# Routing both feed-forward layers of a two-layer kernel in two phases of tokens, results kept in slot order

## The chip, the cores and the metric

The kernel runs on one core of a Trainium2 chip. Such a core has five engines that run side by side and meet only at semaphores: TensorE (PE, matmuls and transposes into PSUM), VectorE (DVE), ScalarE (ACT), GpSimd (POOL) and SyncE (SP, which here only issues DMAs). Sixteen DMA engines move data between DRAM and the on-chip SBUF. The metric is device time in microseconds (us), the median of three executions; lower is better.

## What is computed

Eight images of 256 x 256 pixels are rebuilt by a three-level Haar transform with learned weights, 32 text rows are appended to each, and the 288 x 8 = 2,304 rows of 256 values (tokens) pass two layers, each an attention and a mixture-of-experts feed-forward network (FFN). Only the two FFNs are touched. Cut to them:

```python
# first layer: 8 experts, top 2 of the better of two groups of four, plus one shared expert
scores = sigmoid(x @ router_weight.T)
# choice by scores + correction_bias inside the better group -> topk_idx (2 of 8)
topk_w = scores[topk_idx] / (their sum + 1e-20)
routed = sum over the two chosen e of topk_w[e] * (silu(x @ w_gate[e]) * (x @ w_up[e])) @ w_down[e]
h = h + routed + shared(x)

# second layer: top 2 of 8 by sigmoid(x @ gate_w.T + lb_bias), shared expert of twice the width
wmean[e] = mean over the tokens that chose e of their normalised weight
h = h + sum over the two chosen e of wmean[e] * mlp_e(x) + shared(x)
```

An expert has a gate and an up matrix of 256 x 128 and a down matrix of 128 x 256. Every float32 product is made of three matmuls on high and low halves (`split3`).

## The kernel before

The 2,304 tokens lie as 18 tiles of 128 partitions, in six groups of three tiles (384 tokens, `NG`, `GT`, `GW`). The stages follow one another: transform (0 to 42 us), first attention (to 127), preparation of the first FFN (layer norm, transposes, high and low halves `xTh`, `xTl`, router logits; to 146), first FFN (to 320), preparation of the second attention (to 337), second attention (to 588), preparation of the second FFN (to 609), second FFN and output.

**First FFN, dense (`experts`).** All nine experts run over all six groups: 54 units of 12 gate and up matmuls over 384 columns and 9 down matmuls over 256. ACT takes silu and the high half, DVE multiplies, takes the low half and adds the weighted result to `h` (L1455; the weights `cmb` are zero for experts not chosen). Six shared units come first; between them DVE works out the choice (`choose_groups`, `compare`, `count`, `chosen`, `weigh`). The sums of squares for the next layer norm are taken while the loop runs.

**Second FFN, routed (`shared_experts`, `chosen_experts`).** Twelve shared units run first. Between them DVE gives every token and each of its two chosen experts a place in a DRAM table `slots` (`sides`, `running`, `places`, `tile_table`); the table holds 48 tiles of 128 rows, each tile of one expert. POOL scatters the rows with 36 indirect DMAs (L641) of 264 columns, the last eight of which carry the token's number. Then 24 pairs of tiles follow, spread over three steps in flight: SP loads a pair (`xg`, L528), PE transposes it (L1873), multiplies by gate and up (L1634 to L1636), transposes the product (L1889) and multiplies by down; ACT and DVE take halves and alternate in writing the weighted result (`yb`). POOL adds each tile to the output with an accumulating indirect DMA (L651), 48 in all. `h` with the shared experts' part has been written to the output before. PE reads each tile's expert number into registers.

**What sets the order** is the order in which each engine's code is written; nothing is rescheduled. The queues of SP and POOL are strictly in order, so a wait in either holds all behind it.

Of the kernel before, what the change touches and what calls it, by code (L numbers as in the profile page):

```python
# [11 lines left out]
ds = bass.ds  # L12
# [22 lines left out]
NSHARED = {0: NG, 1: 2 * NG}  # L35
STAGE = {"c": 0, "e": NG, "p": 2 * NG}
U1 = NG * 9

LAG = 2
# [22 lines left out]
CL = 7  # L62
SLOT = 24
NTILE = 2 * SLOT
NPAIR = NTILE // 2
RW = 264
NXG = 4
NYR = 6
PADJ = 16
ROW_N = 5  # L70
SRT = (NT, CL * CL, 2 * CL, SLOT, NE, NE)
# [33 lines left out]
def build(nc, A, out):  # L105
# [43 lines left out]
    rwh = [keep(f"rwh{x}", [P, KC, NE], F32R) for x in range(2)]  # L149
    rwl = [keep(f"rwl{x}", [P, KC, NE], F32R) for x in range(2)]  # L150
    cmb = keep("cmb", [P, NT, 10])
    lt = keep("lt", [P, P])
    srt = keep("srt", [P, sum(SRT)])
    tokid = keep("tokid", [P, NT, RW - D], I32)
# [86 lines left out]
    fk = [R1 + 3 * FW]  # L241
    xnc = seq("xnc", [P, 2, GT, D], cur=fk)
    sc = seq("sc", [P, NT, NE], cur=fk)
    sv = seq("sv", [P, NT, NE], cur=fk)
    ra = seq("ra", [P, NT, NE, NE], cur=fk)
    t1 = seq("t1", [P, NT, NE], cur=fk)
    t2 = seq("t2", [P, NT, NE], cur=fk)
    t3 = seq("t3", [P, NT, NE], cur=fk)
    tot = seq("tot", [P, 2 * NE], cur=fk)
    ftmp = fk[0]  # L250
    hk = [fk[0]]
    sg = seq("sg", [P, 2, GW], cur=hk)
    aa = seq("aa", [P, 2, GW], cur=hk)
    ah = seq("ah", [P, 2, GW], F32R, cur=hk)
    al = seq("al", [P, 2, GW], F32R, cur=hk)


# [21 lines left out]
    ak = [max(k1[0], o[0], wk[0], hk[0])]  # L279
    recb = at("recb", [P, NGQ, POS], F32, ak[0])  # L280
    a1raw = seq("a1raw", [P, KC, 3 * P], cur=ak)
    lgT = seq("lgT", [NE, 2, GW], cur=ak)
    assert ak[0] - 4 * NGQ * POS >= max(k1[0], o[0], wk[0], hk[0])
    xnp = at("xnp", [P, 2, GT, D], F32, ak[0])
# [4 lines left out]

    rk = [R1 + 3 * FW]  # L290
    xaug = seq("xaug", [P, NT, RW], cur=rk)
    rsc = seq("rsc", [P, NT, NE], cur=rk)
    r1 = seq("r1", [P, NT, NE], cur=rk)
    r2 = seq("r2", [P, NT, NE], cur=rk)
    r3 = seq("r3", [P, NT, NE], cur=rk)
    rsv = seq("rsv", [P, NT, NE], cur=rk)
    rtot = seq("rtot", [P, 2 * NE], cur=rk)
    side = seq("side", [P, 2, 1 + NT, CL], cur=rk)
    run0 = seq("run0", [P, 2, PADJ + NT, CL], cur=rk)
    run1 = seq("run1", [P, 2, PADJ + NT, CL], cur=rk)  # L300
    place = seq("place", [P, 2, NT, CL], cur=rk)
    more = seq("more", [P, 2 * CL, NT], cur=rk)
    ntile = seq("ntile", [P, 2, CL], cur=rk)
    below = seq("below", [P, 2, CL, CL], cur=rk)
    first = seq("first", [P, 2, CL], cur=rk)
    rbase = seq("rbase", [P, 2, CL], cur=rk)
    pos = seq("pos", [P, 2, NT], cur=rk)
    posI = seq("posI", [P, 2, NT], I32, cur=rk)
    passed = seq("passed", [P, 2, SLOT, CL - 1], cur=rk)
    tile_e = seq("tile_e", [P, 2, SLOT], cur=rk)  # L310
    tile_i = seq("tile_i", [P, 2, SLOT], I32, cur=rk)
    which = seq("which", [P, NTILE, NE], cur=rk)
# [12 lines left out]
    ar = seq("ar", [P, 2, 2, P], cur=wr)
    ahr = seq("ahr", [P, 2, 2, P], F32R, cur=wr)
# [2016 lines left out]
```

## Time and profile before

| | us |
|---|---|
| median of 3 executions | 778.22 |
| lowest, highest | 777.83, 781.39 |
| profiled execution, its own time | 781.39 |
| its span | 779.6 |
| PE busy | 688.0 (88%) |
| DVE, ACT, POOL busy | 513.2, 327.9, 242.1 |
| mean granted PE clock, as a share of full | 0.954 |

The profile is one execution. Its page gives busy time by engine, the span in 40 slices, the chain that ended last and the costliest groups of instructions; the trace behind it can be read by stretch, by engine in order of time, by line, by wait and by DMA. In a row in order of time the first number is the start and the second the length; in brackets stands the idle time ahead of it on its engine and who ended it. PEclk 1.00 is 2.4 GHz, 0.50 is 1.2 GHz. Matmuls overlap, so a stage's time on PE is read from first to last start.

### The profile page before, as it was taken

The numbers are of one execution on the slowest core, as the hardware profiler recorded it, in microseconds if no ns is written. First come the engines' busy times: TensorE is split into PE (matmuls) and PEld (weight loads), VectorE is DVE, ScalarE is ACT, GpSimd is POOL, SyncE is SP. The second block draws the span as 40 slices with busy tenths as digits, with TensorE's granted clock in tenths as the row PEclk, the third lists the DMA queues.
The fourth block names the chain that finished last, engine by engine and source line by source line (L and its number), as shares of the span: only waits on it lengthen the run. The fifth ranks groups of instructions, "written<-read, shape, count | busy, mean of one in ns | idle before, by whom it ended". The sixth has DMA issues, their size and how long they took to land.

```text
span 779.6 us, 13456 instructions
## 1 busy us (share of the span) xinstructions
PE 688.0 (88%) x4604; PEld 535.0 (69%) x4604; DVE 513.2 (66%) x1114; ACT 327.9 (42%) x599; POOL 242.1 (31%) x207
## 2 busy tenths in 40 slices
PE   5889996999999999999999999999998877888930
PEld 4569993799999999875544444434475777788830
DVE  7976767597777777847666666646778575455520
ACT  1234453533333333323677677656543322344420
POOL 0125652000000000044012533212262037788785
PEclk9999995999999999999999999969999999899975
DMA  8780000000000000046455466600230025788664
GB/s 321 288 292 1 1 1 0 2 1 1 1 0 0 0 0 0 1 116 139 62 107 101 96 103 97 106 13 17 63 154 0 1 83 180 235 152 151 106 74 54
DMA packets 37372, 60.81 MB, mean 78 GB/s; under 512 B 8284, under 2 KB 31484, under 8 KB 36680
## 3 DMA queue, kind: packets, MB, share of 16 engines
q1 hardware_dynamic: 23880, 46.30, 21.9%
q0 software_dynamic: 8640, 11.16, 8.4%
q10 hardware_dynamic: 4800, 2.66, 2.0%
q8 instruction: 32, 0.52, 0.3%
q14 instruction: 20, 0.16, 0.1%
HBM read 38.96 MB, written 27.60 MB: 85 GB/s over the span
## 4 chain that ended last, share of the span: by engine, by line
PE 70%; DVE 15%; issue 5%; ACT 3%; DMA 3%; POOL 3%; POOLq 0%; SPq 0%; DVEq 0%; ACTq 0%
PE PS L1634 14%; PE PS L1636 12%; PE PS L1635 12%; PE PS L2018 8%; PE PS L1993 5%; PE PS L2002 5%; PE PS L2026 3%; POOL out_tokens L651 2%; PE PS L2109 2%; DVE MX L1542 1%; PE PS L1873 1%; DVE stats L1083 1%; PE PS L1642 1%; PE PS L1732 1%; DVE xn L1092 1%
## 5 line engine op out<-in xcount | busy, mean ns | idle before, releaser
L1542 DVE TENSOR_REDUCE MX<-PS 128x2 f32<-128x576 f32 x144 | 108.5, 755 | 62.5 <-PE PS L2002 61.5
L884 ACT ACTIVATE PR<-PS 96x768 f32<-96x768 f32 x144 | 115.9, 807 | 59.4 <-PE PS L1993 57.2
L651 POOL DMA_INDIRECT out_tokens<-yb,ids x48 | 74.3, 1548 | 17.7 <-issue 13.4
L1634 PE MATMUL PS<-xTh,W0h 128*128 (+1 forms) x216 | 73.1, 338 | 0.3 <-DVE aa L1435 0.3
L1636 PE MATMUL PS<-xTl,W0h 128*128 (+1 forms) x216 | 72.7, 337 | 0.0
L1635 PE MATMUL PS<-xTh,W0l 128*128 (+1 forms) x216 | 72.7, 337 | 0.0
L1455 DVE SCALAR_TENSOR_TENSOR h<-PS,cmb,h 128x256 f32 (+1 forms) x162 | 68.4, 478 | 5.1 <-issue 1.2
L2018 PE MATMUL PS<-PR,VA 128*32 128x288 f32 x768 | 69.0, 435 | 0.6 <-ACT yr L918 0.6
L581 POOL MEMSET neg<- 2x576 f32 x1 | 0.6, 569 | 198.6 <-DVE h L1455 198.6
L2002 PE MATMUL PS<-KS,QS 48*128 48x288 f32 x288 | 54.9, 377 | 7.3 <-DVE MX L1542 7.1
L1993 PE MATMUL PS<-QS,KS 50*96 50x384 f32 x288 | 60.8, 420 | 0.4 <-DVE MX L1542 0.4
L1993 PEld LDWEIGHTS PS<-QS,KS 50*96 50x96 f32 x288 | 23.5, 160 | 50.2 <-ACT PR L884 26.5
L823 ACT ACTIVATE sg<-PS 128x384 f32<-128x384 f32 x54 | 26.4, 489 | 67.3 <-PE PS L1636 67.2
L1435 DVE TENSOR_TENSOR aa<-sg,PS 128x384 f32<-128x384 f32 x54 | 29.9, 553 | 35.8 <-ACT sg L823 35.7
L591 POOL TENSOR_TENSOR ql<-qf,qh 128x288 fp32r<-128x288 f32 x24 | 19.0, 798 | 110.3 <-ACT qh L855 110.2
L641 POOL DMA_INDIRECT slots<-xaug,posI x36 | 35.9, 997 | 55.5 <-issue 54.9
L827 ACT ACTIVATE ah<-aa 128x384 fp32r<-128x384 f32 x54 | 28.4, 526 | 46.4 <-DVE aa L1435 46.4
L2002 PEld LDWEIGHTS PS<-KS,QS 48*128 48x128 f32 x288 | 28.2, 191 | 27.1 <-DVE MX L1542 13.4
L1634 PE MATMUL PS<-W0h,ah 128*128 128x256 f32 x162 | 45.6, 281 | 0.9 <-DVE al L1440 0.9
L1636 PE MATMUL PS<-W0l,ah 128*128 128x256 f32 x162 | 45.8, 283 | 0.0
L1635 PE MATMUL PS<-W0h,al 128*128 128x256 f32 x162 | 45.6, 282 | 0.0
L1634 PEld LDWEIGHTS PS<-xTh,W0h 128*128 128x128 f32 x216 | 40.5, 188 | 0.6 <-DVE aa L1435 0.5
(319 smaller groups left out, 1757.1 us busy)
## 6 DMA issues: line engine op xcount, KB each, us to landing
slots<-in_pads SPq DMA_DIRECT2D x2, 3168.0 KB, 17.7
xg<-slots SPq DMA_DIRECT2D x24, 264.0 KB, 3.4
QS<-scrH SPq DMA_DIRECT2D x28, 144.0 KB, 4.5
W1raw<-in_w SPq DMA_DIRECT2D x2, 1920.0 KB, 9.3
W0raw<-in_w SPq DMA_DIRECT2D x1, 3456.0 KB, 11.4
scrH<-qh SPq DMA_DIRECT2D x8, 432.0 KB, 2.5
scrL<-ql SPq DMA_DIRECT2D x8, 432.0 KB, 2.7
wD<-in_wD SPq DMA_DIRECT2D x1, 2304.0 KB, 11.7
```

The source lines that it names most:

```text
L641: pool.indirect_dma_start(slots[:, :], row_at(ap=posI[:, c, j:j + 1], axis=0), xaug[:, j, :], None, bounds_check=NTILE * P - 1, oob_is_err ...
L651: pool.indirect_dma_start(out[:, :], row_at(ap=ids[:, q, a:a + 1], axis=0), yb[:, q % NYR, a, :], None, bounds_check=TOK + SLOT * P - 1, o ...
L884: A_(PR[0:KT, ca:cb + 1:cb - ca, :], PS[0:KT, b:b + 2, 0:CW], ACT.Exp).then_inc(s["e_exp"], 1)
L1435: V.tensor_tensor(aa[:, b], sg[:, b], PS[:, 2 + b, 0:GW], ALU.mult).then_inc(s["u_mul"], 1)
L1455: ins = V.scalar_tensor_tensor(out=hj, in0=PS[:, b + t // 2, (t % 2) * D:(t % 2) * D + D], scalar=cmb[:, ds(g * GT + t, 1), e:e + 1].squee ...
L1542: V.tensor_reduce(MX[:, hf, z:z + NSH // 2 + 1:NSH // 2], PS[:, b:b + 2, 0:POS], AX_X, ALU.max).then_inc(s["e_mx"], 1)
L1634: M(out_, wh, xh, start=(start and c == 0), stop=False)
L1635: M(out_, wl, xh, start=False, stop=False)
L1636: ins = M(out_, wh, xl, start=False, stop=(stop and c == n - 1))
L1993: ins = M(PS[0:KT, 2 * (U % 2) + a, 0:CW], KS[i % NQB][r, g * POS + kt * KT:g * POS + kt * KT + KT], QS[i % NQB][r, g * HQ + cc * CW:g * H ...
L2002: ins = M(PS[:, bank + a, 0:POS], QS[i % NQB][r, c * P:c * P + P], KS[i % NQB][r, g * POS:g * POS + POS], start=True, stop=True, tile_posi ...
L2018: ins = M(PS[32 * hh:32 * hh + 32, 6, 0:POS], VA[i % 2][:, kt, Y_G[n], :], PR[:, c0:c0 + 3, :].rearrange("p c w -> p (c w)")[:, hh * POS:h ...
```

## The change

Both FFNs now use one path: shared experts first, then 25 pairs of tiles each.

- **Two phases of tokens.** Phase 0 holds the first two groups (6 tiles of tokens, 19 table tiles), phase 1 the other four (12 tiles, 31 table tiles): 50 table tiles, 25 pairs. Each phase gets its own logits sum, choice, places and scatters. Ranks come from matmuls with a strictly lower triangular matrix and with ones (`rank`, 7 and 13 of them) in place of the running sums on DVE.
- **First FFN.** The 48 dense expert units are gone; the six shared ones stay. POOL scatters 36 tiles of rows before the image attention and gathers 36.
- **Results in slot order.** A pair's result is written unweighted to a DRAM table `results` by SP, at the place that its rows had in `slots`. When all pairs of a phase are written, POOL gathers each token tile's two result rows with two indirect DMAs (`gb`), and DVE adds both to `h` with the token's two weights (`combine`). The accumulating scatters to the output, the token numbers and the weights by tile are gone; the output is written from `h` at the very end.
- **Overlap.** The six token tiles of phase 0 are combined in steps 15 to 20 of the pairs (`COMBINE`), all twelve of phase 1 behind the last pair. In the first layer the next layer norm, transposes and halves follow group by group.
- Router logits are twelve matmuls with 16 or 8 columns per group straight into token order, in place of six wide ones, a copy and three transposes.

```diff
-NSHARED = {0: NG, 1: 2 * NG}
-SLOT = 24
-NTILE = 2 * SLOT
-RW = 264
+HALVES = (1, 2)
+PHG = (2, 4)
+NPH = len(PHG)
+J0 = [GT * sum(PHG[:n]) for n in range(NPH)]
+NJ = [GT * n for n in PHG]
+PTL = [2 * n + NE - 1 for n in NJ]
+T0 = [sum(PTL[:n]) for n in range(NPH)]
+NPAIR = (sum(PTL) + 1) // 2
+NTILE = 2 * NPAIR
+NXG = 4
+NYR = 4
+NGB = 6
+AHEAD = 7
+RANK_N = (3, 4)
...
+COMBINE = [15, 16, 17, 18, 19, 20] + [NPAIR + 2] * 12
...
+            def pair_in(q):
+                for n in range(phase_of(2 * q), phase_of(2 * q + 1) + 1):
+                    if n not in landed:
+                        sp.wait_ge(s[f"r_s{n}"], 16 * 2 * NJ[n] * (L + 1))
...
+            def pair_out(q):
+                sp.wait_ge(s[f"r_ye{q % 2}"], uses(L, 2, q % 2) + q // 2 + 1)
+                sp.dma_start(results[2 * q * P:2 * (q + 1) * P, :].rearrange("(a p) c -> p a c", a=2), yb[L][:, q % NYR, :, :]).then_inc(s[f"d_y{q % NYR}"], 16)
+            for q in range(AHEAD):
+                pair_in(q)
+            for q in range(NPAIR):
+                pair_out(q)
+                if q + AHEAD < NPAIR:
+                    pair_in(q + AHEAD)
...
-                pool.indirect_dma_start(out[:, :], row_at(ap=ids[:, q, a:a + 1], axis=0), yb[:, q % NYR, a, :], None,
-                                        bounds_check=TOK + SLOT * P - 1, oob_is_err=True, compute_op=ALU.add).then_inc(s[f"r_y{q % NYR}"], 16)
...
+            for n in range(NPH):
+                pool.wait_ge(s["n_xn"], STAGE[FFN[L]] + sum(PHG[:n + 1]))
+                pool.wait_ge(s["f_pos"], NPH * L + n + 1)
+                for j in range(J0[n], J0[n] + NJ[n]):
+                    for c in range(2):
+                        pool.indirect_dma_start(slots[:, :], row_at(ap=posI[:, c, j:j + 1], axis=0), xaug[:, j, :], None,
+                                                bounds_check=NTILE * P - 1, oob_is_err=True).then_inc(s[f"r_s{n}"], 16)
+            for n in range(NPH):
+                last_pair = (T0[n] + PTL[n] - 1) // 2
+                for b in range(NYR):
+                    pool.wait_ge(s[f"d_y{b}"], 16 * (uses(L, NYR, b) + (last_pair - b) // NYR + 1))
+                for j in range(J0[n], J0[n] + NJ[n]):
+                    wait(pool, s["r_cmb"], NT * L + j - NGB + 1)
+                    for c in range(2):
+                        pool.indirect_dma_start(gb[L][:, j % NGB, c, :], None, results[:, :], row_at(ap=posI[:, c, j:j + 1], axis=0),
+                                                bounds_check=NTILE * P - 1, oob_is_err=True).then_inc(s[f"d_g{j % NGB}"], 16)
...
+        def combine(L, j):
+            dve.wait_ge(s[f"d_g{j % NGB}"], 32 * (L * (NT // NGB) + j // NGB + 1))
+            own(V.scalar_tensor_tensor(out=h[:, j, :], in0=gb[L][:, j % NGB, 0, :], scalar=wgt[:, 0, j:j + 1], in1=h[:, j, :], op0=ALU.mult, op1=ALU.add))
+            own.settle()
+            V.scalar_tensor_tensor(out=h[:, j, :], in0=gb[L][:, j % NGB, 1, :], scalar=wgt[:, 1, j:j + 1], in1=h[:, j, :], op0=ALU.mult, op1=ALU.add).then_inc(s["r_cmb"], 1)
...
+        for g in range(PHG[0], NG):
+            for j in range(g * GT, g * GT + GT):
+                if COMBINE[j] >= NPAIR + 2:
+                    combine_stats(j)
+            own.settle()
+            moments(g * GT, GT)
+            low("e", g - 2, g % 2 * 2)
+            invert(g * GT, GT)
+            images_rows(g)
...
+        def rank(part, R):
+            for ph in PARTS[part]:
+                a, n = J0[ph] + ph, NJ[ph]
+                r = R[ph]
+                M(r, lt[:, :], sel[:, a:a + n + 1, :], start=True, stop=False)
+                for j in range(n):
+                    M(r[:, j + 1:n + 1, :], ones[:, :], sel[:, a + j:a + j + 1, :].broadcast_to([P, n - j, NE]), start=False, stop=(j == n - 1))
...
-        prep("c", xnc, 2, 0)
+        prep(0, lambda g: 2 + g % 2 * 2)
         pe.wait_ge(s["w_split0"], NG)
-        experts(0)
+        shared_experts(0)
+        chosen_experts(0)
         rows_for_images()
```

POOL's queue from the end of the first attention to the start of the second, before (`neg`, `MX`, `ql`, `VA` belong to the second attention):

```order
L574 COMPARE_AND_BRANCH
L578 TENSOR_TENSOR a1l<-a1raw,a1h 128x768
L581 MEMSET neg_166 2x576
L582 MEMSET MX 128x256
L591 TENSOR_TENSOR ql<-qf_153,qh 128x288 x3
```

and now:

```order
L587 COMPARE_AND_BRANCH
L591 TENSOR_TENSOR a1l<-a1raw,a1h 128x768
L602 DMA slots<-xaug,posI 6400x256 x36
L611 DMA gb_188<-results,posI 128x256 x36
L618 MEMSET neg_150 2x576
L619 MEMSET MX 128x256
```

36 scatters and 36 gathers now stand between the two attentions, ahead of everything that POOL does for the second.

DVE in the first FFN behind the low half (`al`) of the fourth shared unit (`ra` holds comparisons, `aa` is the next unit's product, `h<-PS` an accumulation), before:

```order
L1440 TENSOR_TENSOR al<-aa,ah 128x384
L1235 TENSOR_REDUCE t_136<-ra 128x144
L1237 TENSOR_SCALAR t_137<-t_136 128x144
L1435 TENSOR_TENSOR aa<-sg,PS 128x384
L1455 SCALAR_TENSOR_TENSOR h<-PS,cmb,h 128x256 x3
```

and now, from the middle of the second phase's `places` on (`q` and `ranks` hold ranks, `posI` the places, `tile_i` the expert of each table tile):

```order
L1253 TENSOR_SCALAR rbase<-first 128x8
L1255 TENSOR_TENSOR q_159<-ranks,rbase 128x96
L1257 TENSOR_TENSOR q_159<-q_159,sel 128x96
L1259 TENSOR_REDUCE qmx<-q_159 128x12
L1260 TENSOR_REDUCE qsm<-q_159 128x12
L1262 TENSOR_SCALAR posI<-qmx 128x12
L1263 SCALAR_TENSOR_TENSOR posI<-qsm,qmx 128x12
L1270 TENSOR_TENSOR passed<-srt,first 128x217
L1272 TENSOR_REDUCE tile_e<-passed 128x31
L1274 CAST tile_i<-tile_e 128x31
L1325 TENSOR_TENSOR aa_191<-sg_190,PS 128x384
L1336 TENSOR_TENSOR h<-PS,h 128x768
```

Two operations between a low half and the next product have become fourteen; the first four of them (`more`, `ntile`, `below`, `first`) stand ahead of these rows.

## Rows read from the trace of the kernel before

**Rows 1.** The page: span, PE's and POOL's totals and the 40 slices of POOL.
```profile
span 779.6 us, 13456 instructions
...
PE 688.0 (88%) x4604; PEld 535.0 (69%) x4604; DVE 513.2 (66%) x1114; ACT 327.9 (42%) x599; POOL 242.1 (31%) x207
...
POOL 0125652000000000044012533212262037788785
```

**Rows 2.** The page, part 4: the chain that ended last, by engine.
```profile
PE 70%; DVE 15%; issue 5%; ACT 3%; DMA 3%; POOL 3%; POOLq 0%; SPq 0%; DVEq 0%; ACTq 0%
```

**Rows 3.** Busy us by stretch (from:to, length, each engine, PEclk, DMA share, GB/s).
```profile
180.00:300.00 120.00, 120.00 (x795) 120.00 (x794) 90.71 (x202) 38.28 (x76) 0.00 (x0) 1.00 0.00 0
...
662.00:668.00 6.00, 4.49 (x19) 3.90 (x20) 2.26 (x5) 1.20 (x2) 4.68 (x5) 0.50 0.93 303
...
680.00:700.00 20.00, 17.86 (x143) 16.46 (x141) 11.45 (x30) 9.50 (x24) 16.53 (x11) 1.00 0.83 162
```

**Rows 4.** PE in order of time (start, us): dense stage's ends, first projection behind it.
```profile
146.24 0.44 PE L1634 MATMUL PS<-xTh,W0h 128*128 128x384 f32 x1
...
319.77 0.28 PE L1636 MATMUL PS<-W0l,ah 128*128 128x256 f32 x1
...
337.32 0.37 PE L1634 MATMUL PS<-xTh,a1h 128*128 128x288 f32 x1 [0.37 <-issue]
```

**Rows 5.** PE in order of time: first pair, two later pairs, end of last.
```profile
665.53 0.57 PE L1634 MATMUL PS<-W1h,xsh 128*128 x1 [1.12 <-DVE xsl L1394]
...
676.30 0.38 PE L1634 MATMUL PS<-W1h,xsh 128*128 x1
...
679.43 0.38 PE L1634 MATMUL PS<-W1h,xsh 128*128 x1
...
748.09 0.28 PE L1636 MATMUL PS<-W1l,ahr 128*128 x1
```

**Rows 6.** POOL's indirect DMAs by line (ns min/median/max), and two in time.
```profile
L641 POOL DMA_INDIRECT slots<-xaug,posI x36: 978/982/1199, 634.5 to 680.1; - x36
...
DMA to landing us min/median/max: 2.4/2.8/5.4
...
L651 POOL DMA_INDIRECT out_tokens<-yb,ids x48: 1544/1548/1585, 681.4 to 771.6; - x48
...
DMA to landing us min/median/max: 3.5/3.8/5.1
...
634.55 1.17 POOL L641 DMA_INDIRECT slots<-xaug,posI  x1 [44.88 <-issue]
...
771.61 1.54 POOL L651 DMA_INDIRECT out_tokens<-yb,ids  x1 [0.31 <-issue]
```

**Rows 7.** DVE in order of time: routing work between units of both FFNs.
```profile
151.62 0.30 DVE L1199 TENSOR_TENSOR sv<-sc,cb 128x144 f32<-128x144 f32 x1
...
153.61 0.31 DVE L1220 TENSOR_TENSOR sv<-sv,t 128x144 f32<-128x144 f32 x1
...
630.08 0.42 DVE L1308 TENSOR_TENSOR more<-PS,srt 128x252 f32<-128x252 f32 x1 [1.00 <-PE PS L1636]
...
633.35 0.18 DVE L1327 TENSOR_SCALAR posI<-pos 128x36 int32<-128x36 f32 x1
...
634.77 0.55 DVE L1350 TENSOR_TENSOR al<-aa,ah 128x384 fp32r<-128x384 f32 x1
```

**Rows 8.** Who PE waited for, 608 to 662 us (total, times, longest).
```profile
PE PS L1634 <- DVE al L1350: 9.1, 6, 3.2
```

**Rows 9.** DMA issues (KB each, median us from issue to landing).
```profile
xg<-slots SPq DMA_DIRECT2D x24, 264.0 KB, 3.4
...
scrH<-qh SPq DMA_DIRECT2D x8, 432.0 KB, 2.5
```

**Rows 10.** DVE in order of time: last accumulation of the first FFN.
```profile
323.33 1.26 DVE L1455 SCALAR_TENSOR_TENSOR h<-PS,cmb,h 128x256 f32<-128x256 f32 x3
```

**Rows 11.** ACT in order of time: one of the last results.
```profile
749.44 0.84 ACT L804 ACTIVATE yb<-PS,tile_w 128x256 f32<-128x256 f32 x2 [2.72 <-DMA out_tokens<-yb,ids]
```

More of the change, by code:

```diff
@@ L388, in img, with phase_of, uses @@
         return t.rearrange("p (j c) -> p j c", j=NT)[:, :, ds(i * RG, RG)]
+    def phase_of(tile):
+        return max(n for n in range(NPH) if tile >= T0[n])
+    def uses(L, ring, n):
+        return L * ((NPAIR - n + ring - 1) // ring)
     def stack_in(eng, i, a):
@@ L1241, in chosen, with places @@
+        def places(ph, before):
+            z, nj = slice(J0[ph], J0[ph] + NJ[ph]), NJ[ph]
+            own(V.tensor_tensor(more[:, :, 0:nj], before[:, nj, :].unsqueeze(2).broadcast_to([P, NE, nj]), srt_part(0)[:, 0:nj].unsqueeze(1).broadcast_to([P, NE, nj]), ALU.is_gt))
             own.settle()
-            own(V.tensor_tensor(part[:, :, :], sel[:, :, :], score[:, :, :], ALU.mult))
+            own(V.tensor_reduce(ntile[:, :], more[:, :, 0:nj], AX_X, ALU.add))
             own.settle()
-            own(V.tensor_reduce(scratch[:, :, 0:1].squeeze(2), part[:, :, :], AX_X, ALU.add))
@@ new lines, in shared_experts @@
+            after = [J0[ph] - CUT + ph - 1 for ph in PARTS[1]]
+            for n in range(nf * NG):
+                if n == 0:
+                    dve.wait_ge(s["u_gu"], UB[L] + 1)
+                    places(0, early)
+                if n == RANK_N[L]:
+                    dve.wait_ge(s["u_gu"], UB[L] + n + 1)
+                    own(V.tensor_copy(ranks[:, :, :], PS[:, 2 + n % 2, GW:GW + (NT - CUT + len(PARTS[1])) * NE].rearrange("p (j e) -> p j e", e=NE)))
+                if L == 1 and n == SUM_N:
+                    dve.wait_ge(s["u_gu"], UB[L] + n + 1)
@@ new lines, in shared_experts @@
+                    select(1)
+                if n == RANK_N[L]:
+                    own.settle()
+                    for ph, a in zip(PARTS[1], after):
+                        places(ph, ranks[:, a:a + NJ[ph] + 1, :])
+                        tile_table(ph)
+                if n == RANK_N[L] + 1:
+                    shares((1e-20, 1e-8)[L])
+                    if L == 0:
+                        weights(t1[:, :, :])
+                if L == 1 and n == RANK_N[L] + 2:
+                    totals()
@@ L1498, in ahead @@
-        def ahead(c, buf):
-            invert(0, REST)
-            xn_(c, 0, buf[:, 0])
-            xn_(c, 1, buf[:, 1])
-        ahead("c", xnc)
+                for j in range(NT):
+                    if COMBINE[j] == i:
+                        (combine_stats if L == 0 else lambda j: combine(1, j))(j)
+        invert(0, REST)
+        xn_("c", 0, xaug[:, 0:GT])
+        xn_("c", 1, xaug[:, GT:2 * GT])
         l0(NG, True, False, False)
@@ L1616, in _ @@
         ready_rows(1)
-        for g in range(NG):
-            low("p", g, 2 * (g % 3))
-            if g + 2 < NG:
-                ready_rows(g + 2)
-        bias_logits()
-        shared_experts()
-        chosen_experts()
+        prep(1, lambda g: 2 * (g % 3))
+        shared_experts(1)
+        chosen_experts(1)
+        for j in range(NT):
+            if COMBINE[j] >= NPAIR + 2:
+                combine(1, j)
     @block.tensor
```

899 lines of the change are left out of this document (367 added, 532 removed).

## The prediction

> **What bounds the kernel now.** I read the page first, then the chain of waits, then stretches of time, then single engines. The page gives a span of 779.6 us, TensorE (PE) busy for 88% of it, and GpSimd (POOL) busy mostly in the last fifth, with nothing between slices 8 and 17, where the first FFN runs [rows 1]. The chain that ended last lies 70% on PE [rows 2]. In 180 to 300 us PE is busy for all of 120 us at the full granted clock (1.00 of 2.4 GHz): the dense FFN is bound by matmuls and by nothing else; in the routed stage PE is busy 17.86 of 20 us, at the same clock, with POOL at 16.53; between the two FFN parts of the second layer the clock was granted at 0.50 [rows 3]. From the first dense matmul (146.24) to the end of the last (320.05) are 173.8 us, 54 units of 3.2; the image attention's first projection starts at 337.32 [rows 4]. The second FFN's 24 pairs of tiles run from 665.53 to 748.37: 82.8 us, one pair per 3.13 in the steady part (676.30 to 679.43) [rows 5]. Behind them only POOL works: its last accumulating scatter starts at 771.61, 1.85 after the one before, lands some 3.8 later, and the span ends [rows 6]. So two things can be gained (dense matmuls in the first FFN, the scatter backlog at the end) and the question is what replaces them.
>
> **The first FFN, from its first matmul to the first projection (now 191.1 us).**
> The change keeps 6 shared units of the 54 and runs 25 pairs. In matmuls alone it is 48 units x 3.2 = 153.6 against 25 x 3.2 = 80. The rest is serial work that has no cover.
> - Start: DVE now chooses the first six tiles' experts before and behind its last low half. Eleven small operations took 2.3 us for 18 tiles [rows 7]; for six I take 1.9, and 1 more for 72 narrow logit matmuls in place of 36 wide ones: **+2.8** (0 to 5).
> - Shared stage: six units of PE work are 19 us, but DVE must place all tokens within them. My count of its work: first places 2.4 and table 0.8, groups for 12 tiles 2.1, comparisons 1.9, selection 1.2, copy 0.3, second places 2.6 and table 1.1, shares 2.0, weights 1.1, together 15.5 (the places of before took 3.5, 630.08 to 633.53, for two sides of 18 tiles [rows 7]). Around it stand, for each of six units, about 2.0 for the product, ScalarE's copy and the low half, 0.9 for the accumulation, 4.2 until the first unit is ready, 4.6 while DVE waits for the second rank matmuls and the up half, and 4 from the last low half to the first pair. In a row: 15.5 + 6 x 2.9 + 4.2 + 4.6 + 1.3 = **43** to the first pair. The second layer's shared stage shows the pattern in a milder form: PE waited 9.1 us for DVE's low half there in six stalls [rows 8]. Bounds: 34 (19 of PE and DVE's 15 laid end to end) and 52 (all of PE's 19 at half clock and half of it uncovered).
> - Scatters: first positions at 6.6 us into the stage, 12 scatters at 1.28 each (0.98 and a gap of 0.30 [rows 6]) end at 23. Second positions at 28, 24 scatters end at 60 and land at 61.5. Pair 9 is the first that needs them, and PE transposes it at about 70; a load takes 3.4 [rows 9]. Both are hidden, the second by 5 us.
> - Pairs: 82.8 + one more at 3.25 = **86.1**. DVE gains two h updates and a bn_stats per step in steps 15 to 20 (1.4 us beside about 1.9 in a step of 3.2); it still fits, to within 1.
> - Tail: all 24 gathers of the second phase wait until the last pair's result is in DRAM. Evacuation 1.2 us, write 2.4 (scrH, larger, took 2.5 [rows 9]), start 0.5, then 23 x 1.28 = 29.5 to the last gather's start, 2.8 until it lands, 1.6 for combining and statistics: **38**. A gather is not in this trace. The nearest row is the plain scatter, the same 128 descriptors of about the same size, 0.98; the accumulating one, 1.55, is the upper bound, and 0.85 the lower, since rows shrink from 1,056 to 1,024 bytes and nothing argues for more. I take 0.98.
> - Behind the last tile: moments, low half, normalise, transpose, two halves: **6.8**, against 14 from the last accumulation now (323.33 [rows 10]), since the earlier groups go under the gathers.
> Sum 2.8 + 43 + 86.1 + 38 + 6.8 = 176.7, that is 14.4 less than 191.1. PE has been nearly idle for 40 us by then, and after a shorter idle the clock stood at 0.50 for 6 us [rows 3]; eight projections of 0.8 us start at that level: +2.5. The first FFN gives **-11.9**.
>
> **The second FFN and the end.** The routing work of DVE comes to about the same sum (16.8 before, 16.5 now), but first positions exist some 20 us earlier, so the first pair no longer waits for its load (1.5 gained). One pair more costs 3.3. The tail: before, 31.2 us from the last matmul to the end of the span. Now: evacuation 1.2 (0.84 the operation itself [rows 11]), write 2.4, start 0.5, 29.5, landing 2.8, combine 1.1, the last group's output 2.9, and 3.5 of end as now: 43.9, so 12.7 more. What ends last before is a backlog of 13 scatters; what ends last now is 24 gathers that could not start earlier. -1.5 + 3.3 + 12.7 = **+14.5**.
>
> **A rule on the way.** POOL's first scatter took 1.17 (634.55), with the low half `al` (634.77, two SBUF inputs) beside it; the median is 0.98 and the longest 1.20 [rows 6, 7]. During the gathers DVE now runs two h updates with two SBUF inputs per tile. I add 1 us per tail, **+2**. If every gather met one, the bound is 48 x 0.2 = 10. The Trainium skill (GPSIMD Engine Reference, Key points) says that GpSimd shares its SBUF interfaces with VectorE and contends with two-input instructions; by that rule the sum would go to the bound, +8 more, while most scatters here ran at 0.98 with such work about.
>
> **Sum.** -11.9 + 14.5 + 2 = +4.6. Against the profiled execution's 781.4 (span 779.6 and 1.8 around it) that is 786.0. That execution was the slowest of three, 3.2 above the median of 778.22; so the forecast is 778.22 + 4.6 = **782.8**.
>
> **Rivals.**
> - *Faster: the routing work is absorbed.* If DVE's work in the six shared units overlaps PE as it does now and the stage takes its lower bound of 34 instead of 43, 9 us go: 773.8; with gathers at 0.85 another 6: 768. For: now each dense unit keeps PE's 3.2 with DVE's routing between. Against: there are three times as many units behind which it hides, and the stalls of [rows 8]. It decides below a stage of 35 us.
> - *Dear gather.* If reading by index costs what accumulating does, 46 x 0.57 = 26 more: 809; halfway 796. For: a different direction and no row. Against: same count of descriptors.
> - *Clock and late scatters.* If PE spends the shared stage and the first pairs at 0.50 (12 us of extra time over 30 us of work, half covered) and pair 9 waits for its scatters: +8 to 12, 793. For: PE would be busy under half of that stage. Against: its chain is DVE's.
> - The forecast's own case is uncertain by 7 from its parts: 776 to 790.
>
> **Chances.** Forecast's case 0.48 (within 0.5% 0.22, slower 0.23, faster 0.03), absorbed 0.25 (faster 0.23, same 0.02), dear gather 0.13, clock or late scatters 0.14 (0.02 of it same). A measurement of this kernel can tell 0.5%, 3.9 us, from no change. Faster 0.26, same 0.26, slower 0.48. The range must take in the absorbed case down to 767 and the halfway price of a gather: 767 to 804.
>
> **What would show it.** In the changed profile: the first pair's gate matmul 42 to 46 us behind the first shared one; 25 pairs in 86; a gather in POOL's line at about 980 ns with gaps of 0.3; 24 of them in a row with PE empty, twice; first projection near 325; the span's last 40 us holding only gathers. Wrong would be: gathers at another price, pair 9 waiting for its load, a shared stage near 34 or over 50, or combining on DVE that lags behind the gathers.

## The result, and where the time went

The changed kernel took 781.69 us (median of 20 executions, 776.71 to 788.84), the kernel before 778.0 (20 executions beside them). The medians lie 3.7 us apart. The ratio, from means and without one slow execution of 788.84, is 1.0039 with a 95% interval of 1.0021 to 1.0057, that is 3.0 us: slower. The forecast was 782.8, slower by 4.6. The profiled execution took 781.16, with a span of 779.4.

The page of the changed kernel answers to [rows 1, 2]:

```profile
span 779.4 us, 13144 instructions
...
PE 648.4 (83%) x4332; PEld 503.1 (65%) x4332; DVE 492.3 (63%) x1102; ACT 311.1 (40%) x576; POOL 278.2 (36%) x268
...
POOL 0124652044714227371121552221360467014075
PEclk9999996577899995699999999999995899999955
...
PE 66%; DVE 17%; issue 7%; DMA 4%; POOL 3%; ACT 2%; POOLq 0%; DVEq 0%; ACTq 0%
...
L611 POOL DMA_INDIRECT gb<-results,posI x72 | 74.4, 1033 | 137.7 <-DMA results<-yb 117.0
L602 POOL DMA_INDIRECT slots<-xaug,posI x72 | 71.8, 998 | 103.3 <-DVEq L1265 82.6
```

PE is 40 us less busy and the span is the same: what was saved in matmuls came back as waiting and as a lower clock. POOL now works in the first FFN too, and L611 says what it waited for: 117.0 us for results to reach DRAM, in four waits.

To see where, I cut both spans at the same landmarks of PE, in order of time (the number is the start, then the duration). In the first FFN of the changed kernel they are the first transposes, the first shared matmul (before: 146.24, [rows 4]), the first pair, the last result, and the first projection (before: 337.32, [rows 4]):

```profile
127.92 2.79 PE L1722 MATMUL PS<-ident,xaug 128*128 128x128 f32 x12 [1.56 <-DVE xaug L1086]
...
153.33 0.67 PE L1588 MATMUL PS<-xTh,W0h 128*128 128x384 f32 x1
...
200.54 0.38 PE L1588 MATMUL PS<-W0h,xsh 128*128 x1 [0.74 <-DVE xsl L1398]
...
283.29 0.28 PE L1590 MATMUL PS<-W0l,ahr 128*128 x1
...
330.11 0.30 PE L1588 MATMUL PS<-xTh,a1h 128*128 128x288 f32 x1
```

The same cuts for every run, in us (each is the difference of two such starts, but the last result counts to its end, and the last stretch of a row ends with the span):

| run | prep 1 | shared 1 | pairs 1 | tail 1 | images | prep 2 | shared 2 | pairs 2 | tail 2 |
|---|---|---|---|---|---|---|---|---|---|
| before | 19.9 | 191.1 in all | | | 256.7 | 15.0 | 56.6 | 82.8 | 31.2 |
| changed | 25.4 | 47.2 | 83.0 | 46.5 | 251.1 | 21.0 | 53.9 | 81.9 | 41.4 |
| e1 | 21.4 | 47.2 | 83.3 | 46.4 | 251.0 | 15.6 | 50.6 | 82.2 | 41.4 |
| e2 | 24.0 | 51.7 | 84.6 | 38.4 | 251.1 | 21.7 | 51.0 | 82.8 | 33.4 |
| e3 | 24.1 | 47.4 | 83.9 | 40.8 | 251.9 | 20.0 | 53.9 | 82.6 | 25.9 |
| e4 | 25.4 | 42.7 | 88.3 | 45.9 | 251.0 | 21.6 | 53.9 | 82.7 | 41.3 |
| e5 | 28.8 | 46.9 | 83.1 | 48.2 | 251.7 | 25.2 | 53.8 | 82.4 | 42.9 |
| e6 | 21.2 | 51.4 | 84.3 | 39.3 | 252.0 | 18.2 | 52.1 | 82.3 | 33.5 |
| e7 | 21.2 | 50.3 | 85.1 | 38.0 | 252.3 | 18.6 | 53.4 | 83.4 | 32.6 |
| e8 | 19.8 | 43.3 | 84.4 | 38.3 | 252.0 | 15.9 | 50.4 | 82.6 | 33.4 |
| e9 | 18.2 | 51.0 | 86.1 | 37.4 | 251.9 | 15.6 | 49.0 | 83.4 | 33.1 |

"Prep" runs from an FFN's first transposes to its first shared matmul, "shared" from there to the first pair's gate, "pairs" to the last result, "tail" to the image attention's first projection or to the end. Each row is one profiled execution. e3 and e4 run the same code as the changed kernel in both preps, and the three show 25.4, 24.1 and 25.4, then 21.0, 20.0 and 21.6, so a difference of about 1 us in one cell says little.

The first FFN from its first shared matmul on takes 176.8 instead of 191.1: 14.3 gained. The second one from its first shared matmul on takes 177.2 instead of 170.7: 6.5 lost. And ahead of the shared matmuls, where I had looked least, 5.5 and 6.0 are lost. Together that is +3.8. The image stage in between isn't touched by the change. Its 5.6 us belong to the profiled execution of the kernel before, whose clock fell there (busy us by stretch, columns as in [rows 3]), while the changed kernel was granted 1.00 in that whole stage:

```profile
510.00:520.00 10.00, 10.00 (x63) 3.49 (x61) 4.83 (x8) 4.71 (x7) 0.00 (x0) 0.50 0.03 6
```

Ahead of the first FFN the changed kernel's execution is 1.5 us longer (127.92 against 126.37 to the first transposes), so outside the FFNs it is 4.0 us shorter. The execution before was 3.4 above its median of 20 and the changed one 0.5 below its own, 3.9 in all. So what differs outside the FFNs fits those two executions, and the two spans, equal by chance, must not be compared as they stand.

The clock of the stretches that matter, in the changed kernel (prep 1, shared 1, prep 2, shared 2) and in the one before (prep 1, prep 2):

```profile
127.90:153.30 25.40, 22.92 (x108) 22.54 (x109) 17.61 (x65) 6.68 (x10) 0.00 (x0) 0.50 0.00 1
153.30:200.50 47.20, 36.25 (x175) 34.75 (x175) 26.56 (x89) 8.51 (x16) 21.52 (x22) 0.72 0.24 79
581.20:602.20 21.00, 19.95 (x108) 19.51 (x109) 12.89 (x40) 6.48 (x9) 0.00 (x0) 0.62 0.00 1
602.20:656.10 53.90, 49.01 (x303) 46.97 (x303) 33.39 (x97) 14.17 (x28) 32.12 (x32) 0.93 0.29 99
```

```profile
126.40:146.20 19.80, 16.40 (x87) 10.37 (x87) 13.69 (x36) 8.86 (x15) 0.00 (x0) 0.73 0.00 1
594.00:608.90 14.90, 12.70 (x87) 7.95 (x87) 10.22 (x21) 8.55 (x14) 0.00 (x0) 1.00 0.00 0
```

Before, PE has slack in prep and runs it at 1.00 in the second layer; now PE is busy 19.95 of 21.00 us there, at 0.62. On the chain that ended last, PE has 58%, ScalarE 34% and VectorE 7% of the second prep before, and PE 92% of it now, the logit lines L1735 and L1737 alone 64%. In the first layer the clock stays at 0.50 for all of prep. The logits became 12 narrow matmuls per group (16 and 8 columns moving). The moment at which the clock falls in the second layer shows the price, in PE's order of time:

```profile
585.08 0.36 PE L1737 MATMUL PS<-rwx,xTl 128*128 128x8 f32 x2
585.30 0.87 PE L1722 MATMUL PS<-ident,xaug 128*128 128x128 f32 x6
585.93 0.46 PE L1735 MATMUL PS<-rwx,xTh 128*128 128x16 f32 x2
586.24 0.57 PE L1737 MATMUL PS<-rwx,xTl 128*128 128x8 f32 x2
586.67 0.57 PE L1735 MATMUL PS<-rwx,xTh 128*128 128x16 f32 x2
```

```profile
586.20:602.20 16.00, 16.00 (x77) 16.00 (x78) 8.80 (x31) 4.86 (x7) 0.00 (x0) 0.50 0.01 2
```

Each logit row holds two narrow matmuls, and such rows follow each other every 0.22 us up to 585.3 and every 0.43 behind 586.2; from there on PE is busy without a gap, at 0.50. A group of three tiles then takes 3.75 us (585.30 is followed by transposes at 588.38, 592.13, 595.89), where the kernel before had one about every 2.1 (its transposes start at 599.61, 601.70 and 603.77).

In the tails POOL is nearly as forecast; these rows hold the first and the last gather of each second phase:

```profile
287.12 1.14 POOL L611 DMA_INDIRECT gb<-results,posI  x1 [28.98 <-DMA results<-yb]
288.56 1.01 POOL L611 DMA_INDIRECT gb<-results,posI  x1 [0.30 <-issue]
...
318.30 1.26 POOL L611 DMA_INDIRECT gb<-results,posI  x1 [0.30 <-issue]
...
741.55 1.01 POOL L611 DMA_INDIRECT gb<-results,posI  x1 [28.61 <-DMA results<-yb]
...
771.83 1.01 POOL L611 DMA_INDIRECT gb<-results,posI  x1 [0.30 <-issue]
```

Twenty-four gathers in a row in each layer, on average 1.36 us from one to the next in the first tail and 1.32 in the second.

### The profile page after: what moved, and what is told of

Read it like the earlier page. It is cut to its first block, busy times and chain, and to the rows that moved or that the text cites. A ratio compares the mean times of both kernels' runs of the same rounds, so it can differ in the third digit from the quotient of the medians.

```text
span 779.4 us, 13144 instructions
## 1 busy us (share of the span) xinstructions
PE 648.4 (83%) x4332; PEld 503.1 (65%) x4332; DVE 492.3 (63%) x1102; ACT 311.1 (40%) x576; POOL 278.2 (36%) x268
## 4 chain that ended last, share of the span: by engine, by line
PE 66%; DVE 17%; issue 7%; DMA 4%; POOL 3%; ACT 2%; POOLq 0%; DVEq 0%; ACTq 0%
PE PS L1588 10%; PE PS L1941 8%; PE PS L1590 8%; PE PS L1589 7%; PE PS L1916 5%; PE PS L1925 5%; PE PS L1949 3%; POOL gb L611 3%; PE PS L1837 3%; DMA gb<-results,posI 3%; PE PS L2032 2%; PE PS L1737 2%; PE PS L1735 2%; PE PS L1722 2%; PE PS L1758 2%
## 5 line engine op out<-in xcount | busy, mean ns | idle before, releaser
L885 ACT ACTIVATE PR<-PS 96x768 f32<-96x768 f32 x144 | 115.8, 807 | 56.3 <-PE PS L1916 53.8
L611 POOL DMA_INDIRECT gb<-results,posI x72 | 74.4, 1033 | 137.7 <-DMA results<-yb 117.0
L602 POOL DMA_INDIRECT slots<-xaug,posI x72 | 71.8, 998 | 103.3 <-DVEq L1265 82.6
L1398 DVE TENSOR_TENSOR xsl<-PS,xsh 128x512 fp32r<-128x512 f32 x50 | 34.5, 691 | 24.3 <-ACT xsh L788 24.0
L1404 DVE TENSOR_TENSOR ar<-sgr,PS 128x256 f32<-128x256 f32 x50 | 21.0, 419 | 41.4 <-ACT sgr L794 41.3
L794 ACT ACTIVATE sgr<-PS 128x256 f32<-128x256 f32 x50 | 19.2, 384 | 69.7 <-PE PS L1590 69.7
L788 ACT ACTIVATE xsh<-PS 128x512 fp32r<-128x512 f32 x50 | 29.7, 595 | 23.5 <-PE PS L1837 23.4
L1588 PE MATMUL PS<-W0h,xsh 128*128 x100 | 30.6, 306 | 7.5 <-issue 6.2
L1588 PE MATMUL PS<-W1h,xsh 128*128 x100 | 30.6, 306 | 7.4 <-issue 4.4
L650 POOL TENSOR_TENSOR recb<-yr,recb 128x1152 f32<-128x1152 f32 x6 | 15.8, 2638 | 50.6 <-DMA recb<-scrR 50.6
L1949 PE MATMUL PS<-xTh 128*128 128x384 f32 x105 | 30.9, 386 | 0.4 <-DVE Ml L1509 0.4
L1837 PE MATMUL PS<-ident,xg 128*128 128x128 f32 x200 | 30.5, 278 | 0.0
L1722 PE MATMUL PS<-ident,xn 128*128 128x128 f32 x36 | 7.8, 378 | 25.3 <-DVE xn L1086 25.2
```

The costliest lines, as they stand in the source:

```text
L602: pool.indirect_dma_start(slots[:, :], row_at(ap=posI[:, c, j:j + 1], axis=0), xaug[:, j, :], None, bounds_check=NTILE * P - 1, oob_is_err ...
L611: pool.indirect_dma_start(gb[L][:, j % NGB, c, :], None, results[:, :], row_at(ap=posI[:, c, j:j + 1], axis=0), bounds_check=NTILE * P - 1 ...
L885: A_(PR[0:KT, ca:cb + 1:cb - ca, :], PS[0:KT, b:b + 2, 0:CW], ACT.Exp).then_inc(s["e_exp"], 1)
L1588: M(out_, wh, xh, start=(start and c == 0), stop=False)
L1837: ins = nc.tensor.transpose(PS[:, q % 2, c:c + P], xg[L][:, q % NXG, a, k * P:k * P + P], ident[:, :])
L1949: M(PS[:, bank, 0:GW], xTh[:, 0, 0:P], xTh[:, 1, 0:GW], start=True, stop=True)
```

## The experiments

All comparisons are with the kernel before, run on the same chip: 777.06 us beside e1 to e4, 778.22 beside e5 to e7, 776.78 beside e8 and e9. The runs come from different chips, so they are compared by their ratios to it. In the cuts of code below `...` marks lines left out.

**e1, wide logits.** The router weights are the stationary operand again and 384 token columns move; ScalarE copies the result and PE transposes it back.

```diff
-                for k in range(KC):
-                    M(all_, xTh[:, k, z], rwx[L][:, k, :], start=(k == 0), stop=False)
-                for k in range(KC):
-                    ins = M(high, xTl[:, k, z], rwx[L][:, k, 0:NE], start=False, stop=(k == KC - 1))
+            split3(PS[0:NE, 6, 0:GW], [(rwx[L][:, k, 0:NE], rwx[L][:, k, NE:2 * NE], xTh[:, k, ds(g * GW, GW)], xTl[:, k, ds(g * GW, GW)]) for k in range(KC)]).then_inc(s["f_lw"], 1)
...
```

> The changed kernel with the expert logits computed as in the kernel before: the router weights stationary, 384 token columns moving, ScalarE's copy and three transposes back per group; all else of the change stays. Theory: in the profile of the changed kernel the time from the first transposes to the first shared matmul is 25.4 us in the first layer and 21.0 in the second, against 19.9 and 15.0 before, because TensorE runs the narrow logit matmuls at 0.50 of the clock, which it holds until the first shared units. With the wide form both stretches return to within 1 us of 20 and 15, the clock is back at 1.00 before the first shared matmul, and the shared stage of the first layer gets 2 to 4 us shorter too: 781.7 - 11 - 3 = 768, range 765 to 772. Rival A: the clock has nothing to do with the form and the stretches are set by the earlier choice of experts on VectorE: 779 to 782. Rival B: only the second layer gives its time back, because the clock was at 0.50 in the first layer before the logits began: 775.

Measured 768.82 us, ratio 0.9903 (0.9872 to 0.9934). Against the changed kernel's 1.0039 that is 1.4%, 10.6 us. Prep fell by 4.0 and 5.4 us, and the clock of the same four stretches was

```profile
128.00:149.40 21.40, 16.87 (x91) 10.63 (x91) 17.56 (x65) 9.35 (x16) 0.00 (x0) 0.74 0.00 1
149.40:196.60 47.20, 36.19 (x175) 34.67 (x174) 26.50 (x89) 8.52 (x16) 21.55 (x22) 0.72 0.23 80
577.30:592.90 15.60, 13.10 (x90) 8.25 (x90) 12.56 (x39) 9.02 (x15) 0.00 (x0) 1.00 0.01 2
592.90:643.50 50.60, 45.41 (x305) 43.35 (x303) 33.02 (x96) 14.18 (x28) 32.06 (x32) 1.00 0.30 105
```

So the form of the logits costs the changed kernel 10.6 us by the ratios. By the two profiled executions it is 12.7: 9.4 in prep and 3.3 in the second shared stage, which starts at the full clock now (in the changed kernel it is at 0.50 for its first 7 us). The first prep came back to 21.4, not to within 1 us of 20. One part of the expectation failed: the first shared stage stayed at 47.2 and 0.72, so its low clock is not inherited from prep.

**e2, phases of four and two groups.** `PHG = (4, 2)`, six tiles still combined under the pairs. The first phase's choice of experts moves behind the last group's low half, since it now needs four groups of logits.

```diff
-PHG = (2, 4)
+PHG = (4, 2)
...
-COMBINE = [15, 16, 17, 18, 19, 20] + [NPAIR + 2] * 12
+COMBINE = [21, 22, 23, 24, 25, 26] + [NPAIR + 2] * 12
```

> The two phases take four groups and two groups instead of two and four (still 50 tiles in 25 pairs), and six tiles are combined under the pairs as before, from step 21 on. 12 gathers stand behind the last pair instead of 24, and 24 scatters instead of 12 ahead of the first. Theory (the tail is the serial run of gathers at 1.31 us each, and nothing else stands there): each tail is 12 x 1.31 = 15.8 us shorter; in the first layer the first pair waits for 24 scatters (positions at 162.8 + 3 for the later choice, 24 x 1.29 = 31, landing 2.9, load 3) and starts 5 us later; nothing in the second layer, where 50 us stand between. 781.7 - 31.5 + 5 = 755, range 752 to 760. Rival: the tail is set by VectorE's combining or by the DMA of the results, and the six tiles left over from the first phase take their place: 768 or more. Rival: the scatters of the first phase delay the first pair in both layers by 10: 765 to 770.

Measured 769.21, ratio 0.9895 (0.9858 to 0.9933): 11 us below the changed kernel instead of 27. The first pair came 4.5 later as expected, but each tail lost 8.0, not 15.8. The trace says why: the gathers of the first phase start at 264.73, and all 36 run without a pause until 311.6.

```profile
264.73 1.05 POOL L611 DMA_INDIRECT gb<-results,posI  x1 [54.31 <-DMA results<-yb]
...
311.60 1.01 POOL L611 DMA_INDIRECT gb<-results,posI  x1 [0.30 <-issue]
```

When the pairs end at 286.9, 17 of them have started and 19 are left, 7 of the first phase ahead of the second phase's 12. The number behind the last pair is not what counts; it is the whole queue from the moment its first result exists. In the second tail the end follows the last gather's start by 7.5 us, as in the changed kernel (7.6). In the first the projection follows it by 13.8 instead of 11.8, so VectorE's work per group is a bound there too. The second shared stage fell by 2.9 besides, which nobody had expected: with the narrow logits still in, its clock was back 3 us into the stage. So the low clock reaches from prep into the next stage, but for how long differs from run to run.

**e3, half the second phase's gathers.** Of each tile of the second phase only the first expert's result is gathered; the second's is left out, and VectorE adds what lies in the buffer.

```diff
-                    for c in range(2):
+                    for c in range(2 if n == 0 else 1):
...
```

> Of each token tile of the second phase only the first expert's result is gathered; the gather of the second expert's is left out in both layers (12 of 24 each), while VectorE still adds what lies in the buffer. So the combining stays and half of POOL's run goes. Theory (gathers bind the tail): 12 x 1.31 = 15.8 us less per layer, 31.6 in all: 750, range 748 to 753. Rival (VectorE's two additions and statistics per tile, or the landing of the results, bind the tail): under 10 per layer, 762 or more.

Measured 759.14 against 750 expected, ratio 0.9765 (0.9731 to 0.9798). The second tail lost 15.5, the full price of 12 gathers; the first lost only 5.7. With half the gathers gone VectorE is next: it waited for a gather once in that tail,

```profile
DVE h L1381 <- DMA gb<-results,posI: 3.3, 1, 3.3
```

against six times and 8.2 us in the changed kernel, since each group of three tiles costs it combining, statistics, moments, a low half and normalising. A gather there is worth 1.32 us only until VectorE's chain takes over, 5.7 us below.

**e4, the second rank product one unit later.**

```diff
-RANK_N = (3, 4)
+RANK_N = (4, 4)
```

> In the first layer the second phase's rank matmuls stand in the fifth shared unit instead of the fourth; nothing else differs. In the profile of the changed kernel TensorE stalls 4.72 us for the selection there. Theory (the shared stage is a chain through VectorE, and TensorE's stall has slack elsewhere): within 1 us of the changed kernel, 781 to 783, as the second positions come later by one unit's work and the first pair does not. Rival (that stall is on the path, and a unit of 3.2 us fills it): 778 to 779.

Measured 779.79, ratio 1.0049 (1.002 to 1.0078), within the error of the changed kernel. Its trace is more telling than its time: the first pair starts 4.5 earlier (shared stage 42.7), and the pairs give it all back (88.3 instead of 83.0), because

```profile
221.80 1.11 PE L1837 MATMUL PS<-ident,xg 128*128 128x128 f32 x4 [3.04 <-DMA xg<-slots]
```

PE waits for the first load that holds a tile of the second phase, which waits for the last scatter (start 214.71), and then runs four us at half clock:

```profile
224.00:228.00 4.00, 4.00 (x20) 4.00 (x20) 1.12 (x3) 0.77 (x2) 0.00 (x0) 0.50 0.07 26
```

So the time fits the expectation, and both of its reasons missed. The second positions came no later: the last scatter starts 63.3 us behind the first shared matmul, against 64.6 in the changed kernel. And the stall was on the path to the first pair, but a second bound, the scatters, stands right behind it. In the changed kernel the last scatter starts at 217.94 and nothing waits; the two chains meet within a microsecond.

**e5, filler beside the narrow logits.** One matmul of 320 columns, read by nobody, ahead of each tile's logits.

```diff
+                for _ in range(FILL):
+                    M(PS[:, 6, 2 * NE * (NT - CUT):4 * P], xTh[:, 0, 0:P], xTh[:, 1, 0:4 * P - 2 * NE * (NT - CUT)], start=True, stop=True)
...
+FILL = 1
```

> The changed kernel as it is, its narrow logit matmuls (16 and 8 columns moving) included, with one more matmul of 320 columns ahead of each tile's logits, 18 per layer, whose result nobody reads. The run with wide logits gave back 4.0 us of the first layer's stretch from transposes to first shared matmul (25.4 to 21.4) and 5.4 of the second's (21.0 to 15.6), and the clock was back at 1.00 there. What that run did not tell apart is the form's own cost and the clock. Theory: it is the clock; TensorE is not slowed by the narrow form at 1.00 (a group then takes 1.9 us and VectorE gives one each 2.1), so added work that keeps the granted clock at 1.00 makes the stretch shorter although TensorE does more: second layer 16 to 18 us, first 22 to 24, total 775 (772 to 778). Rival: the narrow form costs by itself, or the clock stays at 0.50 all the same; then 18 more matmuls of 0.27 us are added per layer to a stretch that TensorE binds: 788 to 792.

Measured 792.57, ratio 1.0193 (1.0125 to 1.026): the rival. The clock hardly moved in either layer's prep,

```profile
126.10:154.80 28.70, 26.20 (x126) 25.80 (x127) 17.59 (x65) 6.69 (x10) 0.00 (x0) 0.56 0.00 1
584.80:609.90 25.10, 24.05 (x126) 23.61 (x127) 12.84 (x40) 6.49 (x9) 0.00 (x0) 0.61 0.01 2
```

and prep grew by 3.4 and 4.2 us, most of the 4.9 per layer that 18 matmuls of 0.27 us make. The total grew by 12 us against the changed kernel, by the ratios; the tails, 1.7 and 1.5 longer, hold a part of that, and why is open. That the wide form brings the clock back is shown; what about the narrow one keeps it away is not.

**e6, e1 and e2 together.**

> Both edits that paid, together: wide logits, and phases of four and two groups. Against the kernel before they gave 0.9903 and 0.9895 alone, the changed kernel 1.0039: each about 11 us. If they stand on different parts of the program (the stretch ahead of the shared stage, and the tail) they add up: 781.7 - 10.7 - 11.3 = 759.7, range 757 to 762. Rival: in the first layer both act on the same chain (positions, 24 scatters, first load), where wide logits bring the positions 4 us earlier and the first pair with them, so nothing is lost; if instead VectorE's shared work sets the first pair, 3 of the 11 are lost: 763.

Measured 764.18, ratio 0.9827 (0.9773 to 0.988). They add up but for 4 to 5 us, and most of that isn't where the rival put it: the second prep takes 18.2 instead of e1's 15.6, and the second shared stage 52.1 instead of 50.6.

**e7, early positions and nine tiles under the pairs.** The first phase's positions wait for their rank matmuls alone.

```diff
-                    dve.wait_ge(s["u_gu"], UB[L] + 1)
+                    dve.wait_ge(s["f_rank"], L + 1)
...
-COMBINE = [21, 22, 23, 24, 25, 26] + [NPAIR + 2] * 12
+COMBINE = [21, 22, 23, 24, 24, 25, 26, 26, 26] + [NPAIR + 2] * 9
```

> The same as the run of both edits, and besides: the first phase's positions wait for their rank matmuls alone and no longer for the up half of the first shared unit as well, and nine tiles instead of six are combined under the pairs of each layer (steps 21 to 26). In the run with phases of four and two groups the first layer's first pair waited 4.60 us for its load, which waits for the 24th scatter, and behind the pairs VectorE took 7.2 us per group of three tiles while the last gather had started at 311.6 and the first projection came at 325.4. Theory: positions 2 us earlier give 2 us of the first pair, and one group less behind the pairs gives 2.7, both in the first layer; nothing in the second: 4 to 5 us below the run of both edits. Rival: three more tiles combined among the pairs cost VectorE 4.1 us there while TensorE's pairs wait for it, so 0 to 2 are left.

Measured 763.77, ratio 0.9828 (0.9772 to 0.9885): nothing that can be told from e6, where 4 to 5 us had been expected. The first layer shows 1.1, 1.3 less and 0.8 more in shared stage, tail and pairs; the second layer's shared stage gave back 1.3.

**e8, phases of three and three groups**, on e7: `PHG = (3, 3)`, with the nine tiles combined in steps 18 to 26, and with the choice of experts one group earlier.

> One size changed against the run with both edits and the early positions: phases of three and three groups (18 scatters ahead of the first pair, 18 gathers behind the last, nine tiles combined under the pairs). Theory, from the two chains measured so far: in the first layer the first pair no longer waits for scatters (4.94 and 0.99 us of waiting there) but for VectorE, and comes 4 to 5 us earlier; the tail counts 18 gathers from the last result, 23.6, in place of 12 that stand behind 24 already queued and end 21 to 25 behind it, so 0 to 2 longer per layer; VectorE's groups behind the pairs stay three. Sum 763.8 - 4.5 + 2 = 761, range 759 to 764. Rival: tails scale with the gathers behind the last pair alone, 6 more of 1.31 in each layer: 763.8 + 15.8 - 4.5 = 775.

Measured 749.28, ratio 0.965 (0.9611 to 0.9689), 12 us better than expected. The tails did what the theory said (+0.3 and +0.8). The rest is outside it: the first shared stage lost 7.0 instead of 4.5, and prep and shared stage of the second layer lost 2.7 and 3.0, where nothing had been expected; in e8 they run at

```profile
563.90:579.80 15.90, 13.14 (x90) 8.25 (x90) 12.51 (x38) 9.15 (x15) 0.00 (x0) 1.00 0.01 2
579.80:630.20 50.40, 46.85 (x304) 44.91 (x302) 32.63 (x98) 14.15 (x28) 32.51 (x32) 0.97 0.31 104
```

and in e7 at

```profile
573.50:592.10 18.60, 14.25 (x90) 8.66 (x90) 13.55 (x39) 9.06 (x15) 0.00 (x0) 0.87 0.00 1
592.10:645.60 53.50, 50.31 (x305) 49.34 (x304) 31.97 (x96) 14.48 (x28) 32.52 (x33) 0.89 0.29 101
```

**e9, the first phase's logits read behind the last low half**, on e7. ScalarE's sigmoid of them moves behind the last group as well:

```diff
-                if g == NG - 2:
-                    raw_scores(L, 0)
+            raw_scores(L, 0)
             choose(L, 0)
...
-                if g == 4:
-                    sigmoid(L, 0)
+            sigmoid(L, 0)
```

> The run with both edits, early positions and nine tiles under the pairs, and besides: VectorE reads the first phase's logits behind its last low half instead of ahead of it. In both runs of the combined edits the second layer's stretch from transposes to first shared matmul was 18.2 to 18.6 us, against 15.6 with wide logits and phases of two and four groups, and TensorE waited 2.35 us for VectorE's last low half in the first layer. Theory: VectorE stands there for logits that TensorE sends back only behind the next group; with the read moved the stretch falls by 2 to 3 in the second layer and by 1 to 2 in the first, but the selection comes as late as before, so the first layer keeps its first pair: 763.8 - 2.5 = 761.3, range 760 to 763. Rival: the choice of experts then holds up the first rank matmuls instead, and nothing is gained: 763 to 765.

Measured 753.73 against 761.3 expected, ratio 0.9688 (0.9648 to 0.9727). Prep lost 3.0 in both layers (2 to 3 and 1 to 2 had been expected), and the second shared stage 4.4 on top, whose clock went from 0.89 to 1.00. With four groups in the first phase VectorE stood ahead of its low half for logits that PE sends back late. In the second prep of e7 it waited 1.8 us for them and PE 4.1 for its low halves; in e9 these are 0.5 and 0.9. The clock of that prep is 0.87 in e7 and 1.00 in e9, and e7's next stage runs its first 12 us at 0.50: the stall of 3 us in the second prep cost 7. This covers the second layer's part of what e6 missed. e8's first phase is complete a group earlier, and 5.7 of its 12 unexpected us lie in the same two stages. That it gains them in the same way is likely and not shown by a run of its own. The 2.5 in its first shared stage, 1.4 in its first prep and 1.5 in its pairs stay open.

e8 has the lowest time here: 27 us, 3.5%, below the kernel before. Its interval overlaps that of e9 just so, and e9's edit wasn't tried on it.

## Why the prediction was close, step by step

The forecast of 782.8 lies 1.1 from the measured median, and the direction was right. The size was 0.39% (0.21 to 0.57), in the case "within 0.5%", to which I had given 0.26, and not in "slower by over 0.5%" with 0.48. The mechanism of both tails was right. That the sum came so close is luck, because misses of both signs cancel:

- **Start, +2.8 in the first layer and nothing in the second: the step that failed.** Measured +5.5 and +6.0, so 8.7 too little. I had priced the narrow logits by their count (1 us for 72 of them) at a clock that I didn't question, and left the second layer's out. They make PE the bound of prep at half clock; e1 gave 4.0 and 5.4 of it back.
- **Shared stage 43: measured 47.2.** The pattern was right (DVE's chain through rank and selection), and the sum was short in three places. From the last low half to the first pair my list says 4 and the sum takes 1.3, so it should have read 45.7; the trace has 4.8. Two waits were too small. For the second ranks DVE waited not 4.6 but

```profile
181.99 0.27 DVE L1346 COPY ranks<-PS 128x104 f32<-128x104 f32 x1 [7.93 <-PE PS L1590]
```

  and the rank matmuls ahead of it (5.17 us) ran at half clock (0.50 from 174.1 to 180), and PE waited 3.82 for the last low half. The "clock" rival was half true: 0.72 in this stage.
- **Scatters hidden, the second by 5 us: by less than 1.** The second positions came at 187.5 (34 us into the stage, not 28). Nothing waited for them, but e4 showed that 4.5 us less of shared stage runs into them.
- **25 pairs in 86.1: 83.0,** and in the second layer, where one more pair was to cost 3.3, 0.9 less. The 24 pairs before were no clean measure: PE had 0.50 just ahead of and beside the first of them [rows 3] and 0.97 over all 24, and the new ones run at 1.00. What else makes a new pair shorter was not separated.
- **Second shared stage -1.5: -2.7,** and the small difference is luck. The stage starts at 0.50, and e1, where it doesn't, took 50.6, 6.0 less than before. PE's waits for DVE's low half fell from 9.1 us before [rows 8] to 1.5. So the new order gained more there than I had put down, and the low clock took half of it back.
- **Tail 38 and group chain 6.8: 39.2 and 7.3.** From the last result to the last gather's start 34.7 (I had 33.6), and 4.5 to the end of its combining (I had 4.4). The clock penalty of 2.5 isn't there: nine warm-up matmuls stand behind the last transposes, at 0.50, and the first projection at 330.11 takes 0.30, the full clock. That is partly the luck of the execution: with the same nine ahead of them the first projections take 0.44 in e3, e5, e6, e8 and e9 and 0.30 in e1, e2, e4 and e7. In e3 the level lasts 1.7 us, which costs about 0.7. So the first FFN from its first shared matmul came out at 176.8, where my sum without the start and with the penalty says 176.4, again by misses that cancel.
- **Second tail +12.7: +10.2.** The last gather starts 33.8 behind the last result, as it should; behind it the end took 7.6 instead of 10.3.
- **Dear gather: fell.** L611 lies at 1,012 ns median, beside 973 for the plain scatter and 1,548 for the accumulating one [rows 6]. The landing took 2.9.
- **Contention, +2: nearly nothing.** All 72 gathers together lie (1,033 - 1,012) x 72 = 1.5 us above their median; three longer ones (1.26) lie in the first tail, where VectorE takes statistics and normalises as well, and one (1.27) under the pairs; in the second tail, with the same additions beside them, all stand at 1.01. The Trainium skill (GPSIMD Engine Reference, Key points) says that GpSimd contends with VectorE instructions that have two SBUF inputs. The second tail shows no such cost beside these additions, and my bound of 10, which gave every gather the longer time, is far off.
- **Absorbed routing: fell as a rival for this kernel,** at 47.2 against its 34, although the best version reaches 43.3 with the same work of DVE.

Counted up: +8.7 (start), +4.2 (shared), -3.1 (pairs), -1.8 (first tail with its penalty and contention), -1.2 and -4.2 (first pair and pairs of the second layer), -3.5 (its tail) make -0.9, which is the distance from +4.6 to +3.7.

## What to carry to other kernels

- Cost a replaced operation at the clock that will stand there, not by its count. Here PE had slack in prep; with the narrow form it had half the clock and became the bound, and in the second layer the low clock reached into the next stage (3.3 us in e1's comparison, 4.4 in e9's).
- A two-phase pipeline has queues on both sides: scatters ahead of a phase's first tile and gathers behind its last. Set its cut so that neither the queue's start nor its end stands alone. Here, with wide logits in each, 3 and 3 groups took 0.965 of the kernel before, 4 and 2 took 0.983 with the late logits and 0.969 without, and 2 and 4 took 0.990, though the small edits beside them were not all the same.
- Cut the span at the same landmarks in both kernels before explaining anything: an untouched stage that differs, here by 5.6 us, can be a property of one profiled execution.

## What was unexpected of the hardware

PE was busy 22.92 of 25.40 us in the first layer's prep and was granted 0.50 all the while; with 18 matmuls of 320 columns added it was busy 26.20 of 28.70, at 0.56; with wide logits it was busy 16.87 of 21.40, less, and got 0.74, and in the second layer 13.10 of 15.60 and 1.00. So between these stretches the fuller one had the lower clock. The Trainium skill (TensorE: Matmul & The Clock Gate, What's actually happening) ties the gate to how busy PE has been recently. If the busy time that the trace shows is taken for that, these rows speak against it; what else separates them was not tested here.
